# Line passes of a directional recurrence: four matmuls of 32 weight columns for each product instead of two of 64

## The chip, the cores and the metric
The kernel runs on one Trainium2 chip, on all eight of its cores (two dies of four). Each core computes 4 of the 32 images and needs nothing from the others. The metric is the time on the device, in microseconds, of the slowest core.

## The reference
The input x is 32 images of 32 channels and 56 x 56 pixels, in f32. Four blocks follow one another, each of the form x = x + block(norm(x)): a 3x3 convolution of rank 4, a state-space block over two orders of the tokens, a depthwise 5x5 convolution, and the last one, which the change touches. That one takes the normalized image and sweeps over it four times, down and up over the rows, then right and left over the columns. In each sweep a line depends on the line before:

```python
def conv1d(x, w, b):                       # 9 taps along the line, 32 -> 32 channels
    y = lax.conv_general_dilated(x, w, window_strides=(1,), padding=[(PAD, PAD)], ...)
    return y + b[None, :, None]
def step(carry, s):
    new = s + jax.nn.relu(conv1d(carry, w, b))
    return (new, new)
```

There are 55, 54, 55 and 54 such steps, 218 in all, and none can begin before the one ahead is done.

## The kernel before
The four blocks are staged one after the other on each core; the scans of the second fill most of the time, and the part of the kernel that matters here is part_spatial, whose line passes run in the last 210 us.

*Layout of a line.* A line of 56 pixels x 4 images x 32 channels lies as 128 partitions x 56 elements (STEP = QB * B = 14 * 4). The partition is 32 * (pixel mod 4) + channel (Q = 4 phases of C = 32), the free index is pixel div 4, then image. In this layout the convolution of 9 taps becomes three products with a 128 x 128 weight matrix: band 0 with the line itself (56 columns), bands -1 and +1 with the line moved by one group of four pixels (52 columns each). Next to them an identity product puts `line + bias` of the coming line into the same PSUM bank, so that the sum in PSUM is conv + bias + line. VectorE then takes max(PSUM, line), which is line + relu(conv + bias), and writes it in place of the line.

*Engines.* TensorE (L1818 on): for each line n it waits for s_line (line n - 1 written), issues the three bands (L1833), each band as two matmuls of 64 weight columns that write partitions 0-63 and 64-127 of the bank `CV[n % 2]`, then the identity product of the next line (L1794, in put_slice, also two matmuls, which waits for s_pre of ScalarE's add_bias), then one bf16 matmul of 448 columns (L1782, keep_warm) whose result nobody reads. Both matmuls of band 1, the last, increment s_cv. VectorE (L1983) waits for s_cv >= 2 n (L1981, `P // HALF_M * n`), then combines and increments s_line. ScalarE writes the biased lines well ahead (L1882), and after the second and the fourth pass it turns the finished lines (L1897 into COLS_T, L1909 into OUT) in four groups (TURN_GROUPS), each as soon as its lines are ready; the last group is shared with VectorE (L1988, L1992). GpSimd and VectorE add the last residual (L1775, L1996), and one DMA (L1760) stores the result.

*Order.* The order on each queue is the order of the source; the two halves of a product are neighbours in it. Each f32 matmul appears in the trace as two records of LDWEIGHTS and two of MATMUL.

*Other lines that are spoken of.* L1804 (average) takes means over channels by four matmuls of 32 columns into the four quarters of a bank, each with an increment of s_avg; L861, L832, L806 and L808 are four-quarter matmuls of the scans; L832 reads every fourth element of its operand. L247 is a 128-wide f32 matmul of 448 columns, L847 a bf16 one with one increment.

Of the kernel before, what the change touches and what calls it, by code (L numbers as in the profile page):

```python
# [27 lines left out]
BATCH, C, H, W = 32, 32, 56, 56  # L28
B = BATCH // CORES
HW = H * W  # L30
P = 128
# [17 lines left out]
Q = 4  # L49
# [1221 lines left out]
STEP = QB * B  # L1271
# [364 lines left out]
KR = 9  # L1636
BANDS = Q + KR - 1
LINES = H
HALF_M = P // 2

TURN_GROUPS = ((10, 14), (6, 10), (2, 6), (0, 2))

# [7 lines left out]
def part_spatial(nc, I, X2, R, bank, fixed, projection, depthwise, out):  # L1650
# [6 lines left out]
    with ExitStack() as ctx:  # L1657
# [91 lines left out]
        with nc.Block() as block:  # L1749
# [28 lines left out]
            def _(pe):  # L1778
# [5 lines left out]
                def put_slice(p, k):  # L1784

                    if p == 2 and k == 1:
                        keep_warm(12)
                        pe.wait_ge(s_turn, len(PIECES) * (len(TURN_GROUPS) - 1) + HALF_PIECES)
                        pe.wait_ge(s_turn2, HALF_PIECES)
                    at = (PASSES[p][1] + k * PASSES[p][2]) * STEP  # L1790
                    n = BASE[p] + k
                    pe.wait_ge(s_pre, n)
                    for m0 in range(0, P, HALF_M):
                        nc.tensor.matmul(CV[n % 2][m0:m0 + HALF_M, 0:STEP], eye[:, m0:m0 + HALF_M],  # L1794
                                         BIASED[:, p % 2, at:at + STEP], start=True, stop=False)

                def average(n, step):
# [25 lines left out]
                for p, (buf, first, way, steps) in enumerate(PASSES):  # L1823
                    for k in range(1, steps + 1):
# [3 lines left out]
                        at = (first + (k - 1) * way) * STEP  # L1828
                        for band, lo, hi in ((0, 0, QB), (-1, 1, QB), (1, 0, QB - 1)):

                            for m0 in range(0, P, HALF_M):
                                w = wr[:, p, (Q - Q * band) * C + m0:(Q - Q * band) * C + m0 + HALF_M]
                                ins = nc.tensor.matmul(CV[n % 2][m0:m0 + HALF_M, lo * B:hi * B], w,  # L1833
                                                       buf[:, at + (lo + band) * B:at + (hi + band) * B],
                                                       start=False, stop=(band == 1))
                                if band == 1:
                                    ins.then_inc(s_cv, 1)
# [74 lines left out]
            def _(v):  # L1912
# [63 lines left out]
                for p, (buf, first, way, steps) in enumerate(PASSES):  # L1976
                    for k in range(1, steps + 1):
                        at = (first + k * way) * STEP
                        row = buf[:, at:at + STEP]
                        n = BASE[p] + k  # L1980
                        v.wait_ge(s_cv, P // HALF_M * n)  # L1981

                        nc.vector.tensor_tensor(row, CV[n % 2][:, 0:STEP], row, ALU.max).then_inc(s_line, 1)  # L1983
                    if p == 1:
# [147 lines left out]
```

## Time and profile before

| | before |
|---|---|
| median of 3 runs | 1189.8 us (1188.67 to 1189.88) |
| profiled execution, its own time | 1191.45 us |
| its span, slowest core (core 4) | 1189.7 us |
| spans of the other cores | 1180.8 to 1188.5 us |
| mean granted TensorE clock, die 0 / die 1 | 0.855 / 0.854 of 2.4 GHz |
| TensorE matmuls busy | 838.3 us (70%), 6726 records |
| weight loads busy | 354.5 us (30%), 6733 records |
| VectorE, ScalarE, GpSimd busy | 853.6, 775.6, 719.0 us |
| line passes, first product to last line | 975.0 to 1175.9 us |

The span is the time between the first and the last instruction of a core; the own time holds what lies around it as well. The busy share of TensorE counts from the modelled start to the modelled end of a matmul, with overlapping ones counted once; it is not the share in which columns stream. In the line passes the starts of the records are more telling than their lengths. All times in the trace are from the span's start.

### The profile page before, as it was taken

How to read it: one execution, taken by the hardware profiler on the slowest of the kernel's cores; microseconds unless marked ns; L12 is line 12 of the kernel's file. 1: busy time of each engine (PE TensorE's matmuls, PEld its weight loads, DVE VectorE, ACT ScalarE, POOL GpSimd, SP SyncE). 2: the span in 40 equal slices, each digit the busy share in tenths (PEclk: the TensorE clock that was granted, in tenths of full speed). 3: DMA queues.
4: the chain of work that ended last, by engine and by line, in shares of the span. 5: the costliest groups of instructions: out<-in, count | busy, mean ns of one | idle time of the engine just before them, and what ended most of it. 6: DMA issues, size and time to landing. Idle time of an engine off the chain costs nothing. (4 is left out here: it accounts for less than half of the span.)

```text
span 1189.7 us, 19234 instructions; the slowest of 8 cores (1180.8 to 1189.7 us)
## 1 busy us (share of the span) xinstructions
PE 838.3 (70%) x6726; PEld 354.5 (30%) x6733; DVE 853.6 (72%) x941; ACT 775.6 (65%) x1710; POOL 719.0 (60%) x466
## 2 busy tenths in 40 slices
PE   0998646656557666766766676566467889999995
PEld 0443211211112112211221221122112347776773
DVE  4253159899999999999999999999999562222222
ACT  1256668777776777787678678777765239646176
POOL 5100149999998898899889888988998400000001
PEclk9999758888777788888888888887778989999998
DMA  6800186766876666667666676776666000000001
GB/s 149 168 1 1 49 182 152 170 154 155 186 169 150 161 153 154 155 158 174 156 156 160 152 157 141 166 174 156 155 156 128 19 5 3 3 2 2 2 3 55
DMA packets 45300, 136.60 MB, mean 115 GB/s; under 512 B 12728, under 2 KB 18738, under 8 KB 44946
## 3 DMA queue, kind: packets, MB, share of 16 engines
q1 hardware_dynamic: 45202, 135.36, 50.2%
q8 instruction: 53, 0.87, 0.3%
q14 instruction: 45, 0.37, 0.1%
HBM read 107.81 MB, written 16.11 MB: 104 GB/s over the span
## 5 line engine op out<-in xcount | busy, mean ns | idle before, releaser
L703 POOL TENSOR_TENSOR a_arena<-a_arena 128x896 f32<-128x896 f32 x223 | 433.9, 1958 | 70.5 <-PE k_bank L861 32.9
L1157 DVE TENSOR_TENSOR_SCAN a_arena<-k_pair,a_arena 128x898 f32<-128x898 f32 x224 | 447.3, 2012 | 8.2 <-ACT k_pair L1038 7.8
L1038 ACT ACTIVATE k_pair<-a_arena,a_a_neg 128x448 f32<-128x448 f32 x448 | 264.8, 623 | 95.1 <-DVE a_arena L1157 88.4
L847 PE MATMUL k_bank<-a_B,a_sel 96*128 96x448 bf16 x224 | 95.4, 426 | 232.0 <-DVE a_arena L1143 174.0
L1143 DVE TENSOR_TENSOR a_arena<-k_bank,a_arena 128x896 f32<-128x896 f32 x140 | 150.9, 1078 | 44.4 <-PE k_bank L847 26.0
L1220 POOL TENSOR_TENSOR a_arena<-a_BS,a_arena 128x896 f32<-128x896 f32 x84 | 151.9, 1808 | 15.1 <-ACT a_BS L1012 6.7
L1775 POOL TENSOR_TENSOR d_OUT<-d_OUT,d_X3BC 128x896 f32<-128x896 f32 x3 | 6.3, 2084 | 221.0 <-ACT d_OUT L1909 221.0
L861 PE MATMUL k_bank<-a_arena,k_ksel 128*32 128x448 f32 x896 | 129.2, 658 | 1.6 <-DVE a_arena L703 1.6
L847 PEld LDWEIGHTS k_bank<-a_B,a_sel 96*128 96x128 bf16 x224 | 23.5, 105 | 321.0 <-DVE a_arena L1143 207.6
L1782 PE MATMUL k_bank<-d_warm 128*128 128x448 bf16 (+1 forms) x263 | 91.4, 375 | 0.3 <-issue 0.2
L247 PE MATMUL k_bank<-a_arena 96*128 96x448 f32 x168 | 69.4, 569 | 31.2 <-DMA a_arena<-a_arena 31.2
L1455 PE MATMUL k_bank<-k_X,k_w_d 64*64 64x208 f32 (+7 forms) x414 | 86.6, 386 | 0.0
L312 ACT ACTIVATE k_X<-a_XH 32x112 f32<-32x112 f32 x112 | 45.2, 404 | 57.1 <-DVE a_XH L357 54.5
L1983 DVE TENSOR_TENSOR d_ROWS_T<-k_pair,d_ROWS_T 128x56 f32<-128x56 f32 x109 | 23.6, 217 | 77.2 <-PE k_pair L1833 77.2
L1983 DVE TENSOR_TENSOR d_COLS_T<-k_pair,d_COLS_T 128x56 f32<-128x56 f32 x109 | 23.6, 217 | 76.8 <-PE k_pair L1833 76.8
L1012 ACT ACTIVATE a_BS<-k_bank 128x448 f32<-128x448 f32 x84 | 45.2, 539 | 47.5 <-PE k_bank L847 47.5
L1794 PE MATMUL k_pair<-d_BIASED,d_eye 128*64 128x56 f32 x872 | 63.4, 224 | 1.2 <-ACT d_BIASED L1882 1.2
L1833 PE MATMUL k_pair<-d_COLS_T,d_wr 128*64 128x52 f32 (+1 forms) x1308 | 60.9, 228 | 0.0
L1833 PE MATMUL k_pair<-d_ROWS_T,d_wr 128*64 128x52 f32 (+1 forms) x1308 | 60.9, 228 | 0.0
L797 PE MATMUL k_bank<-a_arena,a_w_dtp 128*128 128x448 f32 x56 | 51.8, 1028 | 6.4 <-DVE a_arena L1109 6.4
L352 DVE TENSOR_TENSOR a_arena<-k_bank,a_arena 128x448 f32<-128x448 f32 x28 | 17.4, 624 | 53.4 <-PE k_bank L247 53.4
L852 PE MATMUL k_bank<-a_arena,a_diag_d 128*128 128x448 f32 x56 | 29.1, 602 | 37.4 <-ACT k_XM L1002 37.4
(195 smaller groups left out, 1466.9 us busy)
## 6 DMA issues: line engine op xcount, KB each, us to landing
a_arena<-dd_scratch SPq DMA_DIRECT2D x112, 448.0 KB, 8.3
a_arena<-c_scratch SPq DMA_DIRECT2D x224, 224.0 KB, 5.9
dd_scratch<-a_arena SPq DMA_DIRECT2D x28, 448.0 KB, 2.5
a_arena<-a_XH SPq DMA_DIRECT2D x112, 56.0 KB, 8.1
a_arena<-a_arena SPq DMA_DIRECT2D x12, 232.0 KB, 12.1
a_arena<-a_arena SPq DMA_DIRECT2D x12, 174.0 KB, 15.1
a_arena<-cw_scratch SPq DMA_DIRECT2D x4, 392.0 KB, 8.0
c_scratch<-a_CR SPq DMA_DIRECT2D x28, 56.0 KB, 7.9
```

What stands on the lines that cost most here:

```text
L247: ins = nc.tensor.matmul(CV[u % 3][:, 0:CHW], wconv[:, kw, :], stv[:, i, c * ROWS:(c + 1) * ROWS, kw:kw + W], start=(kw == 0), stop=(kw == 2))
L703: eng.tensor_tensor(HC[:, gu % 4, :, :], HS[:, gu % UNITS_M, :, 1:], CS[:, g % C_SLOTS, gu % HALF_UNITS, :].unsqueeze(1).to_broadcast([P, ...
L847: nc.tensor.matmul(BK[:, 0:T], sel[:, u, :], B3[:, k % 2, :], start=True, stop=True).then_inc(s_bsp, 1)
L861: ins = nc.tensor.matmul(Y[C * q:C * (q + 1), 0:T], ssum[:, :], HC[:, gu % 4, q % DG, :], start=False, stop=(pair % NG == NG - 1))
L1038: ins = nc.scalar.activation(decays(gu, dg), DDB[:, k % 2, br * DG + dg, 0, :], ACT.Exp, scale=a_neg[:, a:a + 1])
L1143: nc.vector.tensor_tensor(DB[:, gu % DB_SLOTS, :, 1:], BK[:, 0:T].unsqueeze(1).to_broadcast([P, DG, T]), DDB[:, k % 2, br * DG:(br + 1) * ...
L1157: nc.vector.tensor_tensor_scan(h, pairs[gu % 2][:, DA_AT:DA_AT + DG * T1], b, 0.0, ALU.mult, ALU.add).then_inc(s_scan, 1)
L1220: nc.gpsimd.tensor_tensor(DB[:, gu % DB_SLOTS, :, 1:], row.unsqueeze(1).to_broadcast([P, DG, T]), DDB[:, k % 2, br * DG:(br + 1) * DG, 1, ...
L1455: ins = nc.tensor.matmul(to[:, :, w0 * B:w1 * B], w_d[src, t, dst], rhs[:, :, (w0 + band) * B:(w1 + band) * B], start=(n == 0), stop=(n == ...
L1782: nc.tensor.matmul(IDLE[:, 0:width], warm[:, 0:P], warm[:, 0:width], start=True, stop=True)
L1794: nc.tensor.matmul(CV[n % 2][m0:m0 + HALF_M, 0:STEP], eye[:, m0:m0 + HALF_M], BIASED[:, p % 2, at:at + STEP], start=True, stop=False)
L1833: ins = nc.tensor.matmul(CV[n % 2][m0:m0 + HALF_M, lo * B:hi * B], w, buf[:, at + (lo + band) * B:at + (hi + band) * B], start=False, stop ...
```

## The change
Every product of a line (L1833) and every identity product (L1794) is made by four matmuls of 32 weight columns, each into its own 32 partitions of the bank, instead of two of 64. All four matmuls of band 1 increment s_cv, so VectorE waits for 4 n instead of 2 n. The operands, the order of the bands and the filler stay as they are.

```diff
-HALF_M = P // 2
...
-                    for m0 in range(0, P, HALF_M):
-                        nc.tensor.matmul(CV[n % 2][m0:m0 + HALF_M, 0:STEP], eye[:, m0:m0 + HALF_M],
+                    for m0 in range(0, P, C):
+                        nc.tensor.matmul(CV[n % 2][m0:m0 + C, 0:STEP], eye[:, m0:m0 + C],
                                          BIASED[:, p % 2, at:at + STEP], start=True, stop=False)
...
-                            for m0 in range(0, P, HALF_M):
-                                w = wr[:, p, (Q - Q * band) * C + m0:(Q - Q * band) * C + m0 + HALF_M]
-                                ins = nc.tensor.matmul(CV[n % 2][m0:m0 + HALF_M, lo * B:hi * B], w,
+                            for m0 in range(0, P, C):
+                                w = wr[:, p, (Q - Q * band) * C + m0:(Q - Q * band) * C + m0 + C]
+                                ins = nc.tensor.matmul(CV[n % 2][m0:m0 + C, lo * B:hi * B], w,
                                                        buf[:, at + (lo + band) * B:at + (hi + band) * B],
                                                        start=False, stop=(band == 1))
                                 if band == 1:
                                     ins.then_inc(s_cv, 1)
...
-                        v.wait_ge(s_cv, P // HALF_M * n)
+                        v.wait_ge(s_cv, Q * n)
```

## Rows read from the trace of the kernel before

**Rows 1.** The page, part 4: the chain that ended last, by line.
```profile
PE k_pair L1833 8%; PE k_bank L1782 5%; PE k_pair L1794 2%; ACT d_OUT L1909 1%; DVE d_X L1940 1%; ACT d_COLS_T L1897 1%; DVE d_bst L1945 1%; DVE d_X L1936 0%; ACT d_ROWS_T L1872 0%; PE k_bank L1455 0%; DVE d_mv L1917 0%; PE k_pair L1804 0%; ACT d_BIASED L1882 0%; DVE d_OUT L1996 0%; ACT d_lvar L1849 0%
```

**Rows 2.** The chain in order of time (start, us), then the timeline at both turns.
```profile
1168.83 0.54 PE k_pair L1833 x12
...
1067.25 9.10 ACT L1897 ACTIVATE d_COLS_T<-d_ROWS_T 32x224 f32<-32x224 f32 x24 [7.90 <-DVE d_ROWS_T L1983]
1073.57 1.89 DVE L1988 COPY d_COLS_T<-d_ROWS_T 32x112 f32<-32x112 f32 x8
...
1169.64 13.42 ACT L1909 ACTIVATE d_OUT<-d_COLS_T 32x224 f32<-32x224 f32 x24 [4.33 <-DVE d_COLS_T L1983]
```

**Rows 3.** The waits of 975 to 1176 us: total us, times, longest.
```profile
DVE d_ROWS_T L1983 <- PE k_pair L1833: 77.2, 109, 2.9
```

**Rows 4.** Timeline of one line: start, length, engine, line, count, idle time before.
```profile
991.32 0.56 PE L1833 MATMUL k_pair<-d_ROWS_T,d_wr 128*64 128x56 f32 x12
...
991.71 0.29 PE L1794 MATMUL k_pair<-d_BIASED,d_eye 128*64 128x56 f32 x4
...
991.93 0.36 PE L1782 MATMUL k_bank<-d_warm 128*128 128x448 bf16 x1
991.96 0.22 DVE L1983 TENSOR_TENSOR d_ROWS_T<-k_pair,d_ROWS_T 128x56 f32<-128x56 f32 x1 [0.69 <-PE k_pair L1833]
992.23 0.43 PEld L1833 LDWEIGHTS k_pair<-d_ROWS_T,d_wr 128*64 128x64 f32 x12 [0.20 <-DVE d_ROWS_T L1983]
```

**Rows 5.** Line L1833, second half: ns of one (min, median, max), first and last start.
```profile
L1833 PE MATMUL k_pair<-d_COLS_T,d_wr x1308: 218/222/263, 1077.4 to 1175.4; 128*64 128x52 f32 x125, 128*64 128x56 f32 x62
```

**Rows 6.** Timeline, single pairs of product records of that line: second and sixth.
```profile
991.42 0.23 PE L1833 MATMUL k_pair<-d_ROWS_T,d_wr 128*64 128x56 f32 x2
...
991.65 0.23 PE L1833 MATMUL k_pair<-d_ROWS_T,d_wr 128*64 128x52 f32 x2
```

**Rows 7.** Timeline, single pairs of its weight loads: second and third.
```profile
991.38 0.14 PEld L1833 LDWEIGHTS k_pair<-d_ROWS_T,d_wr 128*64 128x64 f32 x2
991.43 0.14 PEld L1833 LDWEIGHTS k_pair<-d_ROWS_T,d_wr 128*64 128x64 f32 x2
```

**Rows 8.** Timeline of L1804: its two groups of loads, its second of matmuls.
```profile
944.21 0.13 PEld L1804 LDWEIGHTS k_pair<-d_mv,k_ksel 128*32 128x32 f32 x4 [1.78 <-DVE d_mv L1917]
944.24 0.13 PEld L1804 LDWEIGHTS k_pair<-d_mv,k_ksel 128*32 128x32 f32 x4
...
944.26 0.19 PE L1804 MATMUL k_pair<-d_mv,k_ksel 128*32 128x4 f32 x4
```

**Rows 9.** Timeline, 448 columns: every second record of L247, L861's two groups.
```profile
36.58 0.54 PE L247 MATMUL k_bank<-a_arena 96*128 96x448 f32 x1
...
37.33 0.54 PE L247 MATMUL k_bank<-a_arena 96*128 96x448 f32 x1
...
179.78 0.58 PE L861 MATMUL k_bank<-a_arena,k_ksel 128*32 128x448 f32 x4
...
180.18 0.56 PE L861 MATMUL k_bank<-a_arena,k_ksel 128*32 128x448 f32 x4
```

**Rows 10.** Timeline: matmul and its waiter, with one increment and with four.
```profile
176.07 0.58 PE L847 MATMUL k_bank<-a_B,a_sel 96*128 96x448 bf16 x1
...
176.69 1.09 DVE L1143 TENSOR_TENSOR a_arena<-k_bank,a_arena 128x896 f32<-128x896 f32 x1 [0.71 <-PE k_bank L847]
...
969.64 0.29 PE L1804 MATMUL k_pair<-d_var,k_ksel 128*32 128x4 f32 x8 [0.83 <-DVE d_var L1926]
...
970.07 0.26 ACT L1849 ACTIVATE d_lvar<-k_pair,k_eps 128x4 f32<-128x4 f32 x1 [10.88 <-PE k_pair L1804]
```

**Rows 11.** Timeline of L832, groups of four quarters: first and fourth of four.
```profile
200.35 0.38 PE L832 MATMUL k_bank<-a_TEMPS,a_w_out 128*32 128x112 f32 x4
...
200.93 0.40 PE L832 MATMUL k_bank<-a_arena,a_skip_w 128*32 128x112 f32 x4
```

**Rows 12.** Windows: stretch, length, busy us of the five engines, granted clock, DMA.
```profile
254.00:257.00 3.00, 1.64 (x25) 0.58 (x17) 3.00 (x3) 2.93 (x8) 3.00 (x3) 1.00 0.86 185
```

## The prediction
> **What bounds the kernel now.** I read the part of the page with the chain first. It gives the line passes, TensorE lines L1833, L1782 and L1794, as 8, 5 and 2% of the span [rows 1]. The chain is listed in order of time, and there each line of a pass is one piece of twelve L1833 records, the last of them at 1168.83 [rows 2]; there are 102 lines ahead of the turn at 1067 us and 102 behind it. So 204 of the 218 lines lie on the path. The other 14 (the last 7 of each half) lie under ScalarE, which works without a pause for 9.10 and 13.42 us from the third group of lines on [rows 2]. The list of waits says the same from the other side: in the first half VectorE waited 77.2 us for L1833 in its 109 lines [rows 3], and TensorE's next products start only behind it. Neither engine is late; they hand one line to and fro. I then took the timeline of a single line [rows 4]. The period is 992.23 - 991.32 = 0.90 us; over the 109 lines of the second half it is (1175.4 - 0.33 - 1077.4) / 108 = 0.904 us [rows 5]. Its parts: the first to the last start of the twelve product records 0.33 us [rows 6], the last one's length 0.22 us [rows 5], from there to VectorE's start 0.08 us, VectorE 0.217 us, back to the first weight load 0.05 us [rows 4]. The eight identity and warm records run inside the last three parts.
>
> **How a group of products runs.** Every f32 matmul shows as two records, and the two column halves start 7 ns apart, so a line is six pairs. The first pair starts at 991.32, the second at .42, the sixth at .65 [rows 4, 6]: 0.10 us, then 0.058 us each. The weights come first: the second and the third pair of loads, 64 columns each, are 0.055 us apart [rows 7], and the matmuls can't go faster than that. The first pair is recorded 0.263 us long against 0.222 [rows 5], that is, it stood waiting 0.04 us for its weights.
>
> **The change, part by part.**
> *Products: 12 records become 24, on the path.* Line L1804 issues exactly the new form, four quarters of 32 columns. Its four start within 0.02 us, and its second four weight loads come only 0.03 us after the first [rows 8]. A width of 32 is thus no longer bound by weights. What binds next is the streaming: L247's records of 448 f32 columns follow each other in 0.375 us (two steps from 36.58 to 37.33 [rows 9]), so 56 take 0.047 and 52 take 0.0435; with 2 ns added for each start (373 ns would be 448 columns twice at the granted 2.4 GHz) 0.049 and 0.046. Four quarters at once are no slower: L861's two groups of four, 448 columns each, start 0.40 us apart, which is 0.375 plus 0.025 of first weight load [rows 9]. So the sixth group starts 0.025 + 2 x 0.049 + 3 x 0.046 = 0.261 us after the line's begin instead of 0.33, and its first quarter ends 0.218 us later (the shortest L1833 record [rows 5], one with no wait in it): 0.479 us instead of 0.554. Gain: 75 ns a line. Bounds of the step: 0.046 from streaming; 0.058 if the old step stays, which puts the sixth group at 0.315 us.
> *Increments of s_cv: 2 become 4, on the path.* VectorE waits for all. After one increment the waiter starts 0.04 us behind the matmul's end (176.65 to 176.69 [rows 10]). After two, it is 0.08 us behind the last end (991.88 to 991.96 [rows 4]). After four, 0.14 us: L1804 ends at 969.93, ScalarE starts at 970.07 [rows 10]. Counted from the end of the *first* quarter (ends are 7 ns apart) these are 0.04, 0.08 and 0.165: about 42 ns for each increment after the first, one after another, although the quarters end together. Two more cost 85 ns a line. Bounds: 0 if they overlapped, 85 as here; I take 85, the row of the same form.
> The Trainium skill, page "TensorE: Matmul & The Clock Gate", section "The cost: per-tile semaphore tail", also says that increments on each tile serialize, at 26.3 ns each and 4.7 ns a tile. By it the tail from the last end would grow by 62 ns, where the rows show about 70; the line would come out even and the kernel at 1189.8 us, an estimate of that page.
> *Sum of the line:* -75 + 85 = +10 to +11 ns. VectorE starts 0.479 + 0.165 = 0.645 us after the begin, against 0.634 now; its own 0.217 us and the way back stay. 204 lines x 11 ns = 2.3 us.
> *Identity products: 4 records become 8, beside other work.* They follow the products. With groups at 0.261, the two identity groups start at 0.307 and 0.356, the last quarter at 0.377 us, ahead of today's second pair at 0.46 [rows 4]. The warm matmul behind them has today 0.15 us to wait after that pair's start (991.78 to 991.93 [rows 4]); with the same wait it starts 0.08 us sooner than now. The next line's products start 0.07 us before its end in both forms, and today that is exactly when VectorE's release arrives [rows 4]. So today the filler just fits, and after the change it has 0.09 us to spare. Cost nothing; were the step 0.058, it would still fit.
> *Edges.* The 14 lines under ScalarE grow by 0.08 us in each half of 7. At the turn VectorE's eight copies begin at 1073.57, last 1.89 us, and ScalarE is busy to 1076.35, its last eight pieces needing some 2.3 us: about 0.5 us to spare. At the end the last L1833 record starts at 1175.4 [rows 5] and its line is over 0.5 us later, while ScalarE's last eight of 24 pieces need at most 4.9 us of the 13.42 that end at 1183.06: 2.2 us to spare [rows 2]. Nothing added.
> The profiled execution took 1191.45 us (span 1189.7), 1.65 above the median of the runs. The sum on it gives 1193.75; on the median 1189.8 + 2.3 = 1192.1 us.
>
> **The rivals.**
> 1. *Increments overlap (not slower).* The four quarters end in four separate column strips, so the added increments could hide partly. If each cost 21 instead of 42 ns, the line would change by 11 - 43 = -32 ns: -6.5 us, 1183.3. It decides from 37 ns per added increment downwards. Against it: the 0.14 us tail was taken from the same form. 0.07.
> 2. *The step stays at 0.058* (something other than weights sets it): +54 ns on the line, 65 x 204 = 13.3 us, 1203.1. For it: no row shows groups of four with about 50 columns in a long series. 0.05.
> 3. *Four short streams share reading.* The nearest long series of four-quarter groups, L832, starts its first group at 200.35 and its fourth at 200.93, so 0.19 us for 112 columns, twice the price of L861 per column [rows 9, 11]. At that price 56 columns take 0.095 and 52 0.088: the sixth group comes 0.218 us later, 229 ns x 204 = 46.7 us and about 1 us of a turn no longer covered: 1237.5. Against it: L832 picks every fourth element (its source does so), the products here read neighbours. 0.05.
> 4. *The front end can't feed it.* A line has 34 records now, 66 then: 13.8 ns each in a line of 0.915 us. The densest stretch that the trace shows is the 32 records from 991.32 to 991.93, 19 ns each [rows 4]. At 19 ns a line takes 1.254 us: 350 x 204 = 71 us plus 2 of the turn, 1263. Against it: L1804's sixteen records start within 0.07 us [rows 8]. 0.06.
> The Trainium skill, page "Runtime: NRT & Kernel Launch", section "Instruction fetch mechanics", speaks of an issue floor of about 20 cycles an instruction. An estimate from it, at 1.2 GHz, is 1.1 us a line and 1231 us. The rows show less than 5 ns an instruction in a burst.
> 5. *The clock falls to 1.2 GHz*, as TensorE streams for a smaller part of a line. It costs the five steps once more, 0.24, and some 0.03 us of length: +55 us, 1247. Against it: stretches with TensorE busy 0.55 of the time keep a granted clock of 1.00 [rows 12]. 0.02.
>
> **How the numbers follow.** The forecast, the same handover with a line of +11 ns, has 0.75. Its own range: step 0.046 without any added start time and 5 ns less of first wait, -13 ns, to step 0.051 and 222 ns length, +14 ns: a line from -2 to +25 ns, 1189.4 to 1194.9. What can be told from no change here is about 0.2%, 2.4 us, so the forecast lies just at the edge, and I split it 0.38 within and 0.37 beyond. Faster 0.07 (rival 1), within 0.2% 0.38, slower 0.37 + 0.05 + 0.05 + 0.06 + 0.02 = 0.55. The range has the forecast's and rival 2's ends, 1188.5 (a microsecond for the spread of the runs) to 1203.1; rivals 1, 3, 4 and 5, together 0.20, lie outside.
>
> **What will show it.** In the timeline of a line: 24 product records, groups of four 0.046 to 0.049 us apart, the product stretch about 0.50 us long instead of 0.56, VectorE 0.14 to 0.15 us behind it instead of 0.08, a period of 0.915 us. The first loads keep their 0.05 us behind VectorE; an idle stretch of about 0.09 us appears between filler and products. If the stretch is 0.55 us or more, the streaming step was wrong; if VectorE follows after less than 0.12, the increments were; if the gaps within a line vary or the first load comes late, it is the front end.

## The result and the profile after

The changed kernel takes 1197.9 us (median of 22 runs) and the kernel before, timed beside it, 1191.4 us (22 runs). The ratio is 1.0048, with a 95% interval of 1.0027 to 1.0070: slower by about 5.7 us (3.2 to 8.3). The ratio is taken over the executions in which neither die ran longer at a lower clock; the medians are of all runs and differ by 6.5 us. The forecast was +2.3 us. The profiled execution took 1193.9 us, its span 1192.1 us on core 5.

The page of the kernel after, parts 1, 3 and 4: busy times, the queue that brings instructions, and the chain by line, which answers to [rows 1]. The edit takes one line out ahead of the passes, so L1833 is now L1832, and L1794, L1782 and L1983 are L1793, L1781 and L1982.

```profile
PE 842.4 (71%) x10221; PEld 334.9 (28%) x10221; DVE 848.4 (71%) x941; ACT 775.8 (65%) x1710; POOL 719.1 (60%) x466
...
q8 instruction: 80, 1.31, 0.5%
...
PE 16%; ACT 2%; DVE 2%; issue 1%; ACTq 0%; DVEq 0%
PE k_pair L1832 8%; PE k_bank L1781 5%; PE k_pair L1793 2%; ACT d_OUT L1908 1%; DVE d_X L1939 1%; ACT d_COLS_T L1896 1%; DVE d_bst L1944 1%; DVE d_X L1935 0%; ACT d_ROWS_T L1871 0%; PE k_bank L1455 0%; DVE d_mv L1916 0%; PE k_pair L1803 0%; ACT d_BIASED L1881 0%; DVE d_OUT L1995 0%; ACT d_lvar L1848 0%
```

The chain is made of the same lines in the same shares. Two things are new, and both are easy to pass over: the chain has 1% of "issue", and the instruction queue has more packets than the same lines of the kernel before:

```profile
q8 instruction: 53, 0.87, 0.3%
...
PE 16%; ACT 2%; DVE 2%; issue 0%; ACTq 0%; DVEq 0%
```

**An undisturbed line.** Timeline of one line of the kernel after, as in [rows 4]; then, from the same line, single groups of four products (the second, the third and the sixth), which answer to [rows 6].

```profile
991.23 0.22 DVE L1982 TENSOR_TENSOR d_ROWS_T<-k_pair,d_ROWS_T 128x56 f32<-128x56 f32 x1 [0.69 <-PE k_pair L1832]
991.50 0.35 PEld L1832 LDWEIGHTS k_pair<-d_ROWS_T,d_wr 128*32 128x32 f32 x24 [0.29 <-DVE d_ROWS_T L1982]
991.50 0.49 PE L1832 MATMUL k_pair<-d_ROWS_T,d_wr 128*32 128x56 f32 x24
...
991.81 0.28 PE L1793 MATMUL k_pair<-d_BIASED,d_eye 128*32 128x56 f32 x8
...
992.02 0.36 PE L1781 MATMUL k_bank<-d_warm 128*128 128x448 bf16 x1
992.14 0.22 DVE L1982 TENSOR_TENSOR d_ROWS_T<-k_pair,d_ROWS_T 128x56 f32<-128x56 f32 x1 [0.69 <-PE k_pair L1832]
992.40 0.35 PEld L1832 LDWEIGHTS k_pair<-d_ROWS_T,d_wr 128*32 128x32 f32 x24 [0.29 <-DVE d_ROWS_T L1982]
...
991.58 0.23 PE L1832 MATMUL k_pair<-d_ROWS_T,d_wr 128*32 128x56 f32 x4
991.62 0.23 PE L1832 MATMUL k_pair<-d_ROWS_T,d_wr 128*32 128x52 f32 x4
...
991.76 0.23 PE L1832 MATMUL k_pair<-d_ROWS_T,d_wr 128*32 128x52 f32 x4
```

From the second group to the sixth are 991.76 - 991.58 = 0.18 us for four steps, 0.046 to 0.049 us each to the nanosecond, where pairs took 0.058. The product stretch is 0.49 us instead of 0.56, and VectorE starts 992.14 - 991.99 = 0.15 us behind the recorded end of the stretch instead of 0.08. The product loads wait for VectorE alone: the filler ends at 992.38, before they start. The period is 0.90 us, as before. So the gain in streaming and the price of two more increments are both there, and they cancel.

**The whole stretch.** Line L1982 of the kernel after (ns of one: min, median, max; first and last start) and the product records of the second half, which answer to [rows 5]:

```profile
L1982 DVE TENSOR_TENSOR d_ROWS_T<-k_pair,d_ROWS_T x109: 215/216/217, 973.1 to 1072.8; 128x56 f32<-128x56 f32 x109
L1982 DVE TENSOR_TENSOR d_COLS_T<-k_pair,d_COLS_T x109: 215/216/217, 1077.4 to 1178.8; 128x56 f32<-128x56 f32 x109
...
L1832 PE MATMUL k_pair<-d_COLS_T,d_wr x2616: 206/209/237, 1076.8 to 1178.4; 128*32 128x52 f32 x124, 128*32 128x56 f32 x63
```

The same row of the kernel before:

```profile
L1983 DVE TENSOR_TENSOR d_ROWS_T<-k_pair,d_ROWS_T x109: 215/217/218, 975.7 to 1073.3; 128x56 f32<-128x56 f32 x109
```

Before, the 108 steps of a half took 97.6 us, 0.904 us each. After, on core 5, they take 99.7 and 101.4 us, though most lines still take 0.904. A mean that is larger than the usual line says that some lines are late. I took the starts of VectorE's 218 updates on each core and called a line late where it came over 15 ns behind the median period. Before, 2 lines a core are late, by 0.05 us in all. After, 16 to 29 lines a core are, by 3.5 to 5.7 us in all. That is all that the passes lost.

**A late line.** Timeline of the kernel after, one of the longest stalls:

```profile
1120.20 0.49 PE L1832 MATMUL k_pair<-d_COLS_T,d_wr 128*32 128x56 f32 x24
...
1120.51 0.28 PE L1793 MATMUL k_pair<-d_BIASED,d_eye 128*32 128x56 f32 x7
1120.84 0.22 DVE L1982 TENSOR_TENSOR d_COLS_T<-k_pair,d_COLS_T 128x56 f32<-128x56 f32 x1 [0.69 <-PE k_pair L1832]
1121.30 0.21 PE L1793 MATMUL k_pair<-d_BIASED,d_eye 128*32 128x56 f32 x1 [0.52 <-issue]
...
1121.44 0.36 PE L1781 MATMUL k_bank<-d_warm 128*128 128x448 bf16 x1
1121.73 0.35 PEld L1832 LDWEIGHTS k_pair<-d_COLS_T,d_wr 128*32 128x32 f32 x24 [0.20 <-issue]
...
1122.37 0.22 DVE L1982 TENSOR_TENSOR d_COLS_T<-k_pair,d_COLS_T 128x56 f32<-128x56 f32 x1 [1.32 <-PE k_pair L1832]
```

Seven identity products are issued, and the eighth, which needs nothing that the seventh doesn't, comes after 0.52 us of idle time, with "issue" as what ended the idle time. VectorE had released the next line at 1121.06, and TensorE took it up at 1121.73. The line is 1.53 us long, 0.63 us late. The list of waits of 965 to 1185 us has such idle time, here its longest entries (total us, times, longest):

```profile
PEld k_bank L1781 <- issue: 3.1, 9, 0.8
PEld k_pair L1793 <- issue: 2.5, 5, 1.4
PEld k_pair L1832 <- issue: 1.9, 8, 0.4
PE k_pair L1793 <- issue: 0.9, 3, 0.5
```

**Where the stalls fall.** Core 5, gaps over 120 ns between two TensorE records of one line number that stand in the same group, the filler's line left out: time, gap, and how many TensorE records (loads and matmuls) went before.

```
1023.97  193 ns   9774 = 38*256 + 46      1092.48  427 ns  14381 = 56*256 + 45
1027.69  125 ns  10030 = 39*256 + 46      1121.30  729 ns  16429 = 64*256 + 45
1041.78  320 ns  11054 = 43*256 + 46      1125.05  242 ns  16685 = 65*256 + 45
1045.51  192 ns  11310 = 44*256 + 46      1136.01  213 ns  17453 = 68*256 + 45
1056.70  437 ns  12078 = 47*256 + 46      1154.18  390 ns  18733 = 73*256 + 45
1060.43  155 ns  12334 = 48*256 + 46      1165.14  231 ns  19501 = 76*256 + 45
1070.79  180 ns  13102 = 51*256 + 46      1168.89  169 ns  19757 = 77*256 + 45
1089.01  445 ns  14125 = 55*256 + 45      1172.63  200 ns  20013 = 78*256 + 45
                                          1176.38  171 ns  20269 = 79*256 + 45
```

All 17 fall at the same place of a block of 256 TensorE instructions, whatever instruction that is (the step from 46 to 45 is one record that the trace lacks). The other cores have 8 to 21 such gaps, every one at one of two places of the block, two apart at most, that are fixed for its core (45 and 46, or 38 and 40 on cores 0 and 6); the kernel before has none on any core. The packets of the instruction queue have the same measure: 16,384 bytes each, 53 for the 13459 loads and matmuls of the kernel before (254 a packet) and 80 for the 20442 of the kernel after (256). They are 27 more for 6983 more instructions. The DMA view of the kernel after in three windows around the stall, 1118.5 to 1120.1, 1120.1 to 1122.2 and 1122.2 to 1123.8 us:

```profile
q8 instruction: 1, 0.02, 4.9%
...
DMA packets 0, 0.00 MB, mean 0 GB/s; under 512 B 0, under 2 KB 0, under 8 KB 0
...
q8 instruction: 1, 0.02, 4.5%
```

The first packet starts at 1118.63 and takes 1.26 us. The stalled record starts at 1121.30, 1.41 us after it has landed. The next packet starts at 1122.38, 1.08 us after the stall ends. The other stalls of the eight cores look alike: most have 1.3 to 1.5 us from the landing to the stalled record and 1.0 to 1.2 us from there to the next packet. So the requests and the stalls look like one loop. In the passes on this core the packets start 3.35 us apart at the least and 3.65 us in the median. Before, the median is 6.9 us, one block of 256 for 256 / 34 lines of 0.904 us.

My theory from here on: TensorE's instructions come in blocks of 256, and one block takes some 3.6 us to get. A line of 66 instructions in 0.904 us asks for one in 256 / 66 x 0.904 = 3.51 us. The rival is that quartered products or their increments stall by themselves, whatever the count.

### The profile page after: what moved, and what is told of

The parts are those of the page before. It is cut to its first block and busy times, and to the rows that moved or that the text cites. A ratio compares the mean times of both kernels' runs of the same rounds, so it can differ in the third digit from the quotient of the medians.

```text
span 1192.1 us, 26217 instructions; the slowest of 8 cores (1181.3 to 1192.1 us)
## 1 busy us (share of the span) xinstructions
PE 842.4 (71%) x10221; PEld 334.9 (28%) x10221; DVE 848.4 (71%) x941; ACT 775.8 (65%) x1710; POOL 719.1 (60%) x466
## 5 line engine op out<-in xcount | busy, mean ns | idle before, releaser
L861 PE MATMUL k_bank<-a_arena,k_ksel 128*32 128x448 f32 x896 | 130.2, 662 | 2.4 <-DVE a_arena L703 1.6
L1781 PE MATMUL k_bank<-d_warm 128*128 128x448 bf16 (+1 forms) x266 | 91.3, 372 | 0.8 <-issue 0.8
L247 PE MATMUL k_bank<-a_arena 96*128 96x448 f32 x168 | 68.6, 564 | 29.3 <-DMA a_arena<-a_arena 28.5
L1982 DVE TENSOR_TENSOR d_COLS_T<-k_pair,d_COLS_T 128x56 f32<-128x56 f32 x109 | 23.6, 216 | 80.4 <-PE k_pair L1832 80.4
L1982 DVE TENSOR_TENSOR d_ROWS_T<-k_pair,d_ROWS_T 128x56 f32<-128x56 f32 x109 | 23.6, 216 | 79.3 <-PE k_pair L1832 79.3
L1793 PE MATMUL k_pair<-d_BIASED,d_eye 128*32 128x56 f32 x1744 | 64.4, 213 | 2.8 <-ACT d_BIASED L1881 1.7
L1832 PE MATMUL k_pair<-d_COLS_T,d_wr 128*32 128x52 f32 (+1 forms) x2616 | 55.2, 214 | 2.2 <-issue 0.2
L1832 PE MATMUL k_pair<-d_ROWS_T,d_wr 128*32 128x52 f32 (+1 forms) x2616 | 54.4, 214 | 2.4 <-issue 0.2
L1455 PEld LDWEIGHTS k_bank<-k_X,k_w_d 64*64 64x64 f32 (+1 forms) x414 | 37.5, 154 | 55.5 <-issue 52.1
```

The costliest lines, as they stand in the source:

```text
L247: ins = nc.tensor.matmul(CV[u % 3][:, 0:CHW], wconv[:, kw, :], stv[:, i, c * ROWS:(c + 1) * ROWS, kw:kw + W], start=(kw == 0), stop=(kw == 2))
L861: ins = nc.tensor.matmul(Y[C * q:C * (q + 1), 0:T], ssum[:, :], HC[:, gu % 4, q % DG, :], start=False, stop=(pair % NG == NG - 1))
L1455: ins = nc.tensor.matmul(to[:, :, w0 * B:w1 * B], w_d[src, t, dst], rhs[:, :, (w0 + band) * B:(w1 + band) * B], start=(n == 0), stop=(n == ...
L1781: nc.tensor.matmul(IDLE[:, 0:width], warm[:, 0:P], warm[:, 0:width], start=True, stop=True)
L1793: nc.tensor.matmul(CV[n % 2][m0:m0 + C, 0:STEP], eye[:, m0:m0 + C], BIASED[:, p % 2, at:at + STEP], start=True, stop=False)
L1832: ins = nc.tensor.matmul(CV[n % 2][m0:m0 + C, lo * B:hi * B], w, buf[:, at + (lo + band) * B:at + (hi + band) * B], start=False, stop=(ban ...
```

## The experiments

Each edit starts from the kernel after or before, as said. "Late" is the sum over late lines, as above.

**e1_q_inc1**: the kernel after with one increment instead of four. The line gets shorter, and so its demand for instructions higher.

```diff
-                                if band == 1:
+                                if band == 1 and m0 == P - C:
...
-                        v.wait_ge(s_cv, Q * n)
+                        v.wait_ge(s_cv, n)
```

> The changed kernel, but of the four quarters of the last band only the last increments s_cv, and VectorE waits for n. Both theories let three increments of 42 ns go: the handover of an undisturbed line falls from 0.904 to about 0.80 us, and the filler's end then holds it at about 0.81. Theory F (the supply of TensorE's instructions: one block of about 256 arrives every 3.5 to 3.8 us at best, which the changed kernel just uses up): 66 instructions a line can't come faster than in 0.90 to 0.98 us, so more lines are late and the mean line stays at 0.90 to 0.95; time 1191 to 1200 us, no gain over the changed kernel beyond 6 us. Rival R (the late lines of the changed kernel come from the four increments or the groups of four, not from the supply): the mean line is 0.81, 90 ns x 204 = 18 us less than before, near 1175 us.

Measured: 1198.5 us, ratio 1.0078 (1.0049 to 1.0108). The undisturbed line falls from 0.904 to 0.828 us, as VectorE starts 0.558 us after the begin instead of 0.636. Nothing of it arrives: 56 to 59 lines a core are late, by 22.5 to 24.9 us. The row of L1982 in the first half (100.8 us) and of the waits of 965 to 1185 us:

```profile
L1982 DVE TENSOR_TENSOR d_ROWS_T<-k_pair,d_ROWS_T x109: 215/216/218, 978.8 to 1079.6; 128x56 f32<-128x56 f32 x109
...
PEld k_pair L1832 <- issue: 12.4, 31, 1.2
PE k_pair L1832 <- issue: 6.7, 19, 0.5
```

218 lines of 66 are 56 blocks of 256: as many lines are late as there are blocks. So it isn't the increments that stall. With fewer of them the stalls are more.

**e2_h_inc1** and **e3_h_inc1_f352**: the kernel before with one increment, with the filler of 448 columns and with one of 352. They measure an increment by itself and my claim that the filler just fits.

```diff
-                                if band == 1:
+                                if band == 1 and m0 == HALF_M:
...
-                        v.wait_ge(s_cv, P // HALF_M * n)
+                        v.wait_ge(s_cv, n)
...
-WARM_WIDTHS = (448,)
+WARM_WIDTHS = (352,)
```

> The kernel before (two halves of 64 columns), but only the second half increments s_cv. The prediction said that in the kernel before the filler's end and VectorE's release come at the same moment. If so, the 37 ns won at the increment are lost to the filler: the line stays at 0.903 us and the time within 1 us of before. If the filler doesn't hold the next products, the line is 0.867 us and the time 7.4 us below before.

> As the run before it, with a filler of 352 instead of 448 columns (40 ns shorter). Increments one after another at 42 ns each: VectorE starts 0.037 us behind the last product's end instead of 0.073, line 0.867 us, 36 ns x 204 = 7.3 us below before, 1184 us. If one increment costs as much as two, the line stays at 0.903. 34 instructions a line are far from any bound of the supply, so both theories on it expect no late lines.

Measured: e2 1193.2 us, ratio 1.0017 (0.9998 to 1.0036); e3 1185.9 us, ratio 0.9962 (0.9947 to 0.9977). Their rows of L1983, e2 first:

```profile
L1983 DVE TENSOR_TENSOR d_ROWS_T<-k_pair,d_ROWS_T x109: 215/217/218, 976.8 to 1074.4; 128x56 f32<-128x56 f32 x109
```

```profile
L1983 DVE TENSOR_TENSOR d_ROWS_T<-k_pair,d_ROWS_T x109: 215/216/218, 975.4 to 1070.1; 128x56 f32<-128x56 f32 x109
```

97.6 and 94.7 us, a line of 0.903 and one of 0.877. In e2 VectorE starts 26 ns sooner after the line's begin than in the kernel before, but the next loads start 68 ns behind its update of s_line instead of 43, and 72 ns before the filler's recorded end: the filler holds the line where it was. With the shorter filler the 43 ns are back and the line is 26 ns shorter. So the second increment costs 25 to 26 ns, and taking it away alone gives nothing, because the filler ties with VectorE. Neither has late lines worth counting.

**e4_q_tiny**: the kernel after with four tiny matmuls (8 columns, 32 weight columns, bf16) ahead of the filler: 74 instructions a line, in the stretch in which TensorE has 0.09 us to spare.

```diff
+                        for m0 in range(0, P, C):
+                            nc.tensor.matmul(IDLE[m0:m0 + C, 0:8], warm[:, m0:m0 + C], warm[:, 0:8], start=True, stop=True)
                         for width in WARM_WIDTHS:
```

> The changed kernel with four tiny matmuls (32 weight columns, 8 columns each, bf16, into the idle bank) ahead of each filler: 8 more instructions a line, 74 in all, about 30 ns of TensorE where the changed kernel has 0.09 us to spare. Theory F: a block of 256 then lasts 3.46 lines, and at 3.5 to 3.8 us a block the mean line is 1.01 to 1.10 us: 22 to 40 us over before, 1213 to 1231. Rival R: the four matmuls are hidden, time as the changed kernel, 1196 to 1199.

Measured: 1225.8 us, ratio 1.0291 (1.0257 to 1.0325). Its row of L1984 in the second half, 116.5 us, and of its page:

```profile
L1984 DVE TENSOR_TENSOR d_COLS_T<-k_pair,d_COLS_T x109: 215/216/218, 1093.8 to 1210.3; 128x56 f32<-128x56 f32 x109
...
q8 instruction: 87, 1.43, 0.5%
```

The undisturbed line is still 0.905 us, so the eight instructions cost nothing where they stand. But 65 lines a core are late, by 32 to 36 us: 218 x 74 / 256 = 63 blocks. The work of the added instructions costs nothing, their number does.

**e5_q_eye64_f240**, and the same kernel once more as **e12_q_eye64_f240_again**: products in quarters with all four increments, identity products in two matmuls of 64, and a shorter filler. 58 instructions a line.

```diff
-                    for m0 in range(0, P, C):
-                        nc.tensor.matmul(CV[n % 2][m0:m0 + C, 0:STEP], eye[:, m0:m0 + C],
+                    for m0 in range(0, P, 2 * C):
+                        nc.tensor.matmul(CV[n % 2][m0:m0 + 2 * C, 0:STEP], eye[:, m0:m0 + 2 * C],
...
-WARM_WIDTHS = (448,)
+WARM_WIDTHS = (240,)
```

> The changed kernel with its four increments and its products of 32 columns, but the identity products in two matmuls of 64 columns, as before, and a filler of 240 instead of 448 columns, since the switch between the two widths makes TensorE's side work longer. 58 instructions a line instead of 66, the path of an undisturbed line unchanged at 0.904 us. Theory F (supply of one block of about 256 instructions in 3.5 to 3.8 us): a block now lasts 4.4 lines, 3.99 us, so the late lines go, mean line below 0.91, time within 2 us of before. Rival R (the late lines come from the 32-column products or their four increments): as many late lines as in the changed kernel, 4 to 6 us over before.

> Again products of 32 columns with four increments, identity products of 64, filler 240: 58 instructions a line. Its line passes were as long as before's in the first look while its whole time was some 4 us over before. Theory F: the halves together 195.3 to 196 us again, and the whole time 3 to 5 us below the changed kernel measured beside it, within 0.2% of before. Rival R2 (something outside the line passes is slower too in all kernels with the narrow products): again 3 to 4 us over before, with the first line later than in before.

Measured: 1194.9 us, ratio 1.0035 (1.0006 to 1.0063), and the second time 1192.4 us, ratio 0.9979 (0.9952 to 1.0006). The row of L1982 of the second:

```profile
L1982 DVE TENSOR_TENSOR d_ROWS_T<-k_pair,d_ROWS_T x109: 215/216/216, 976.0 to 1073.7; 128x56 f32<-128x56 f32 x109
```

In both profiled executions, each half takes 97.6 to 98.2 us on every core, with 0 to 3 late lines of 0.8 us at most. The whole time of e12 isn't over the kernel before, so its second rival, something slower outside the passes, falls as well. The two matmuls of 64 start 0.42 us after the line's begin, where the four of 32 start after 0.31 us in the kernel after; with the shorter filler that stays off the path. The products still run in quarters with four increments, so the rival falls for them; that it isn't the other form of the identity products or the filler is for e4, e9 and e13 to show. The whole time is less clear than the passes. In the first of the two the passes of the slowest core begin at 978.7 us, in the second at 976.0, and the whole times differ likewise. The passes are the better measure here.

**e11_changed_again**: the kernel after unchanged, on the same chip as e12.

> The changed kernel itself, beside the next two on one chip. 3 to 6 us over before. Theory F: 16 to 30 late lines a core, 3.5 to 5.7 us in sum, all other lines 0.904 us, the two halves together 198.5 to 201 us where before has 195.2.

Measured: 1201.4 us, ratio 1.0059 (1.0027 to 1.0091), late 5.5 to 11.3 us in 25 to 37 lines. The slowest core:

```profile
L1982 DVE TENSOR_TENSOR d_ROWS_T<-k_pair,d_ROWS_T x109: 216/216/218, 977.5 to 1079.6; 128x56 f32<-128x56 f32 x109
```

102.1 us, and 103.7 in the second half, against 97.7 and 97.7 in e12. The loss comes again, and its size varies by a factor of two or so between executions: a block asked for every 3.51 us is just more than the supply gives.

**e9_h_tiny20**: the kernel *before*, products in halves, with twenty tiny matmuls in place of the filler: 72 instructions a line.

```diff
+                        for m0 in [C * (t % Q) for t in range(20)]:
+                            nc.tensor.matmul(IDLE[m0:m0 + C, 0:8], warm[:, m0:m0 + C], warm[:, 0:8], start=True, stop=True)
```

> The kernel before, its products and increments untouched, but instead of the filler's one matmul of 448 columns there are twenty of 8 columns (32 weight columns, bf16, idle bank): 72 instructions a line instead of 34, and less TensorE time than the filler took. Theory F: a block lasts 3.56 lines, so at 3.5 to 3.8 us a block the mean line is 0.98 to 1.07 us, 16 to 34 us over before, with late lines at every block. Rival R (the form of the products, not the number of instructions): undisturbed, 0.904 us a line, time as before.

Measured: 1247.0 us, ratio 1.0476 (1.0414 to 1.0538). Two effects are mixed here. On most cores the clock fell in a part of the passes, so I read only second halves in which it was 1.00 throughout, those of cores 2 to 6. Shown is the shortest of them: core 5, second half, the row of L1985 and the window of 1110 to 1200 us (the busy times of the five engines, then the granted clock, 1.00, and the DMAs).

```profile
L1985 DVE TENSOR_TENSOR d_COLS_T<-k_pair,d_COLS_T x109: 215/217/218, 1101.3 to 1209.2; 128x56 f32<-128x56 f32 x109
...
1110.00:1200.00 90.00, 82.97 (x3202) 67.44 (x3200) 19.25 (x89) 34.04 (x95) 4.19 (x2) 1.00 0.02 5
```

107.9 us, 0.999 us a line, while the undisturbed line is 0.903: 107.9 - 108 x 0.903 = 10.4 us late in one half. On cores 2, 3, 4 and 6 the second half takes 110.5 to 114.2 us, 13.0 to 16.7 us late. So the count alone makes late lines, with products in halves and two increments too.

**e8_h_inc1_f0**: the kernel before with one increment (as e2) and no filler, `WARM_WIDTHS = ()`: 32 instructions a line.

> The kernel before with one increment on the last half and no filler at all: 32 instructions a line. Line 0.877 us as with the filler of 352 columns, 5.3 us below before, 1185 us, no late lines, if the clock stays at its upper level without the filler. If the filler keeps the clock up, the granted clock falls to 0.50 in the line passes and the time is above 1225 us.

Measured: 1184.9 us, ratio 0.9923 (0.9893 to 0.9953), 94.6 to 94.7 us a half on every core, no late lines, granted clock 1.00 in both halves. The line is 0.877 us as in e3, so with 352 columns the filler bound nothing any more.

```profile
L1983 DVE TENSOR_TENSOR d_ROWS_T<-k_pair,d_ROWS_T x109: 215/217/218, 974.0 to 1068.7; 128x56 f32<-128x56 f32 x109
```

**e6_q_eye64_inc1_f0**: products in quarters, one increment (as e1), identity products in two of 64 (as e5), no filler: 56 instructions in a line of 0.828 us, a block in 3.79 us.

> Products of 32 columns, identity products of 64, one increment on the last quarter, no filler: 56 instructions a line. The handover is that of the run with one increment, 0.828 us a line. Theory F: a block lasts 4.57 lines, 3.79 us, about what the supply gives, so few lines are late: mean line 0.83 to 0.86, 10 to 15 us below before, 1176 to 1181 us. If the filler is needed for the clock, the granted clock of the line passes falls from 1.00 to 0.50 and a line takes over 1.1 us: above 1225 us. Rival R: late lines as in the run with one increment (0.1 us a line), near 1190 us.

Measured: 1202.3 us, ratio 1.0095 (1.0062 to 1.0127). On six cores the halves take 89.4 to 90.5 us, late 0.9 to 1.5 us: the line is as short as hoped and it is fed. The first halves, at a granted clock of 1.00, have 0 to 0.5 us of that; most of the rest are three or four lines in 3.4 us at a granted clock of 0.50 behind the turn. On cores 2 and 5 the second half takes 118.5 and 118.2 us. Core 2, the rows of L1982 and the window of 1070 to 1180 us:

```profile
L1982 DVE TENSOR_TENSOR d_ROWS_T<-k_pair,d_ROWS_T x109: 216/217/218, 972.5 to 1062.5; 128x56 f32<-128x56 f32 x109
L1982 DVE TENSOR_TENSOR d_COLS_T<-k_pair,d_COLS_T x109: 217/217/218, 1067.3 to 1185.9; 128x56 f32<-128x56 f32 x109
...
1070.00:1180.00 110.00, 110.00 (x2813) 85.58 (x2807) 21.71 (x100) 42.50 (x128) 4.17 (x2) 0.50 0.01 3
```

The granted clock is 0.50 there, 1.2 GHz, for the whole half. It fell on all cores just after the turn and came back on the six. In the eight executions of e6 one to six cores, others each time, have a mean granted clock of 0.79 to 0.82. Ahead of that TensorE had stood idle: the turn is as long as before, but its warm matmuls end earlier. Core 0's timeline at the turn, with 1.44 us idle before the first products of the second half:

```profile
1057.58 0.81 PE L1781 MATMUL k_bank<-d_warm 128*128 128x512 bf16 x3
...
1059.83 0.33 PE L1793 MATMUL k_pair<-d_BIASED,d_eye 128*64 128x56 f32 x4 [1.44 <-ACT d_BIASED L1881]
```

**e10_q_eye64_inc1_turn18**: e6 with 18 warm matmuls at the turn instead of 12.

```diff
-                        keep_warm(12)
+                        keep_warm(18)
```

> The run with 56 instructions a line and no filler (products of 32 columns, identity products of 64, one increment), with 18 instead of 12 warm matmuls at the turn between the second and the third pass, where TensorE stood idle for 1.6 us and its clock fell. If the idle stretch at the turn is what lets the clock fall, the granted clock stays at 1.00 through both halves on all cores, each half takes 89.4 to 90.6 us as on the undisturbed cores of that run (97.6 before), and the time is 12 to 16 us below before, 1175 to 1179 us. If the lines themselves keep TensorE too little busy, some cores stay at 0.50 again and the time is near 1200 us.

Measured: 1177.1 us, ratio 0.9891 (0.9849 to 0.9934), the fastest of all and 1.1% under the kernel before. All cores have halves of 89.4 to 89.6 us, 0 to 3 late lines, 0.2 us at most. No core of its six executions has a mean granted clock under 0.83, so the idle time at the turn is what cost e6 its clock. (e10 ran on another chip than e6; e13, on that of e6 and with 18 warm matmuls too, has 1.00 on all cores behind the turn.) Its rows of L1982, and windows of both halves with a granted clock of 1.00:

```profile
L1982 DVE TENSOR_TENSOR d_ROWS_T<-k_pair,d_ROWS_T x109: 215/217/218, 975.3 to 1064.6; 128x56 f32<-128x56 f32 x109
L1982 DVE TENSOR_TENSOR d_COLS_T<-k_pair,d_COLS_T x109: 216/217/218, 1069.5 to 1159.1; 128x56 f32<-128x56 f32 x109
...
980.00:1060.00 80.00, 72.30 (x2712) 52.63 (x2704) 21.01 (x97) 60.36 (x135) 0.00 (x0) 1.00 0.02 5
1075.00:1155.00 80.00, 72.38 (x2715) 52.83 (x2703) 20.88 (x97) 39.82 (x116) 4.19 (x2) 1.00 0.02 5
```

Against e1 it has ten instructions a line fewer, and the whole 22 to 25 us of late lines are gone. It has no filler either, but e13, below, has none and stalls.

**e13_q_f0_turn18**: the kernel after with four increments, without the filler, and with 18 warm matmuls at the turn: 64 instructions in 0.904 us, a block in 3.62 us.

> The changed kernel without the filler, with 18 warm matmuls at the turn: 64 instructions a line, 4 lines a block, 3.62 us. Theory F: between 58 instructions (0 to 0.8 us of late lines a core) and 66 (3.5 to 5.7): 1.5 to 3.5 us. If the filler caused the late lines, none; if the number of instructions has nothing to do with them, 3.5 to 5.7 as in the changed kernel.

Measured: 1214.9 us, ratio 1.0110 (1.0034 to 1.0186); the whole time tells nothing of the theory, for the clock fell in the first half on six cores. Core 2, window of 990 to 1070 us:

```profile
990.00:1070.00 80.00, 62.99 (x2256) 48.53 (x2244) 15.18 (x70) 45.24 (x97) 0.00 (x0) 0.56 0.02 4
```

Cores 3 and 5 kept it, with halves of 98.9 to 99.5 us and 2.9 and 3.1 us late. The second half of core 3:

```profile
L1982 DVE TENSOR_TENSOR d_COLS_T<-k_pair,d_COLS_T x109: 216/216/218, 1071.0 to 1170.2; 128x56 f32<-128x56 f32 x109
```

In the second half the clock was 1.00 on all eight cores, and they take 98.1 to 99.6 us, 0.3 to 1.9 us late, against 99.5 to 101.4 in the kernel after. So the late lines are there without the filler, and two instructions fewer make them fewer; that agrees with the theory. It also shows that leaving out the filler is not safe for the clock everywhere, though e8 and e10 had no such loss.

**All together.** Instructions in a line, the undisturbed line, what a block of 256 then has to come in, and what came, at a granted clock of 1.00:

```
kernel       instructions   line us   256 in us   late us a core      mean us a block, measured
before            34         0.904      6.81      0.05                6.8
e5, e12           58         0.904      3.99      0 to 0.8
e10               56         0.828      3.79      0 to 0.2
e6                56         0.828      3.79      0 to 0.5 in the first half
e13 (2 cores)     64         0.904      3.62      2.9 and 3.1             3.67
after             66         0.904      3.51      3.5 to 5.7          3.57 to 3.61
after (e11)       66         0.904      3.51      5.5 to 11.3         3.61 to 3.71
e9 (5 cores)      72         0.903      3.21      10.4 to 16.7 in one half  3.55 to 3.76 (second half)
e1                66         0.828      3.21      22.5 to 24.9        3.61 to 3.66
e4                74         0.905      3.13      31.8 to 36.4        3.64 to 3.71
```

The last column is the time of both halves over their blocks: core 5 of the kernel after has (99.7 + 101.4) / (216 x 66 / 256) = 3.61 us. Wherever a block is asked for every 3.62 us or faster, it takes 3.55 to 3.76 us, about 14 ns an instruction, and it matters neither how the products are cut, nor how many increments they make, nor what the added instructions do. From 3.79 us up the supply holds, but for single lines.

The place of the stalls says the same. Gaps of the kind listed above number 45 to 48 a core in e1, 48 to 52 in e4, 11 to 42 in e9, 16 to 30 in e11, 4 to 14 in e13, 0 to 2 in e5, e6, e10 and e12, and none in e2, e3 and e8. Every one of them, in every kernel, falls at the same two places of the block of 256 as on that core of the kernel after, whatever instruction stands there.

## Why the prediction was partly right and where it failed

**What bounds the kernel: right.** The chain has the same lines, and both halves carry the whole difference: on core 5, 99.7 + 101.4 against 2 x 97.6 us is 5.9 us more, against 5.7 from the ratio.

**Streaming step: right.** Groups at 0.046 and 0.049 us were forecast and came. The sixth starts 0.260 us after the first, forecast 0.261. Rivals 2 (a step of 0.058) and 3 (shared reading) are excluded by that.

**Length of the last group: the mis-sized term.** I took 0.218 us for its first quarter, the shortest record of a pair [rows 5]. It measured 0.209 us. So VectorE starts 0.636 us after the begin instead of the forecast 0.645. The line's +11 ns became 0: -83 ns for the products, +85 ns behind them, -2 on the rest.

**Increments: the sum right, its make-up not.** From the end of the first quarter to VectorE's start are 0.165 us, as forecast. But 42 ns isn't the price of an increment. In the kernel after, the four updates of s_cv come 14, 57, 99 and 142 ns behind that end. With one increment, on the last quarter (e1), the update comes 64 ns behind the same end, so three increments fewer bring it (142 - 64) / 3 = 26 ns each. The other (64 - 14) / 3 = 17 ns are there without them, one quarter's completion behind the other's. The kernel before and e2 say the same of halves: updates at 14 and 56 ns with two increments, at 31 with one, on the last half. Rival 1 is excluded. The difference matters for anyone who takes increments away: three fewer bring 78 ns, not 126. The 26 ns agree with the 26.3 ns that the Trainium skill states (page "TensorE: Matmul & The Clock Gate", section "The cost: per-tile semaphore tail"). The 17 ns for each further quarter stand against its 4.7 ns a tile, and here the measurement decides. By that page I had an even line. An even line is what came, though not by the page's terms.

**Identity products and filler: right, and off the path.** The filler ends before the loads start. By the record there are 0.02 us between them, where the loads came 0.07 us before its end in the kernel before: the 0.09 us of room came, but not as the idle stretch of 0.09 us that the forecast named as its sign. The tie that I read in the kernel before ("today the filler just fits") is shown by e2 against e3.

**The front end: the step that failed.** The forecast of the whole time, 204 lines each by the same amount, was wrong in kind: no undisturbed line got longer, and the loss came from a few late ones. Rival 4 had the place and even the number, 13.8 ns an instruction in a line of 0.915 us. I gave it 0.06 because sixteen records of L1804 start within 0.07 us [rows 8]. That row shows how fast instructions go that are already in the queue. It says nothing about how fast a long series is refilled. The row to read was the page's count of q8 packets: 53 for the kernel before against its 13459 TensorE instructions shows that they come in blocks of about 256, and the blocks' spacing in the passes shows the supply that the change would double. Its price was wrong too: 19 ns an instruction was the rate of a stretch that nothing had pressed, and 1263 us came of it. At the measured 3.6 us a block the cost is 56 blocks x (3.6 - 3.51) = 5 us.

The Trainium skill, page "Runtime: NRT & Kernel Launch", section "Instruction fetch mechanics", gives blocks of 16 KiB for 256 instructions, and the trace agrees: 16,384 bytes a packet, stalls 256 records apart. It calls the crossing of a boundary mostly hidden, and gives as the reason that instructions are issued no faster than one in about 20 cycles. Here the measurement decides: with 58 instructions in 0.904 us and 56 in 0.828 the crossing was hidden but for single lines, with 64 and more in 0.904 it was not. Nor do the rows bear out the 1.1 us a line that the prediction estimated from that figure: the undisturbed lines take 0.904 us with 66 instructions, and 0.828 in e1.

**The clock (rival 5): right for this change.** The granted clock stays at 1.00 in the passes of the kernel after. It fell only in kernels that lost the filler (e6, e9, e13).

The median lies in the stated range, and slower was the likelier sign, but that is luck in good part. The forecast's own range ended at 1194.9 us, and only rival 2, which did not come, stretched it to 1203.1. The interval of the loss, 3.2 to 8.3 us, doesn't hold the forecast's 2.3. The loss came the way of the rival that had 0.06, and the forecast's own sum, with its term mended, gives a line of no change.

**What stays open.** Why one block comes in time and the next is 0.1 to 0.7 us late at the same demand (the packets ahead of the 113 gaps of the kernel after took 1.11 us in the median, the others 0.96, so their own time may be a part of it), and why the kernel after lost 3.5 to 5.7 us in one execution and 5.5 to 11.3 in another. Which part of the 3.6 us (request, the packet's 0.9 to 1.5 us, the 1.4 us after it) could be shortened wasn't tried. Which core loses its clock without the filler, and when, isn't settled by e6, e9 and e13.

## What to carry to other kernels

Cutting a matmul into more column tiles multiplies instructions, so divide the length of a long stretch by its TensorE instructions, loads included: here about 14 ns each was the least that could be kept up, and 15 ns had next to no stalls, however fast a burst of them runs. Put the semaphore increment on the last tile alone, and look at what was tied with the old wait: here a filler that ended at the same moment kept the 26 ns back. If an edit makes a loop shorter, look at the stretches around it that were sized to it, as the warm matmuls at the turn, since a gap there can cost the clock of what follows.

## What the hardware showed that was not expected

- TensorE's instructions came in packets of 16,384 bytes with mostly 1.0 to 1.2 us from a stalled instruction to the next packet's start, 0.9 to 1.5 us for the packet and 1.3 to 1.5 us from there to the stalled instruction. A series that asked for 256 in 3.2 us or less stalled in nearly every block, one that asked for them in 3.5 or 3.6 us in some, and one with 3.8 us or more hardly ever.
- Four matmuls in four column tiles that start 7 ns apart complete 17 ns apart, by their updates of s_cv, and each further increment adds 26 ns (the kernel after against e1; 17 and 25 ns in the kernel before against e2).
- Product loads of 64 columns started 72 ns before the recorded end of a 448-column filler, though VectorE's release had come 25 ns sooner than they needed (e2).
- With the same instructions on all cores, the granted clock stayed at 0.50 after an idle time of some 1.4 us at the turn on two cores of eight for over 110 us, and came back to 1.00 after 3.4 us on the other six (e6).
